# Slot attention of a four-layer kernel: two pairs of sequences in one staggered order, and the gates of the next layer turned at once

## The chip, the cores and the metric

The kernel runs on the 8 cores of one Trainium2 chip (two dies, cores 0 to 3 and 4 to 7). Every core runs the same program on its own 4 of the 32 sequences, and no core talks to another. The metric is the device time in microseconds of the slowest core, the median over several executions. One execution was profiled. Each core has five engines with a queue of instructions each: TensorE (PE, its weight loads are PEld), VectorE (DVE), ScalarE (ACT), GpSimd (POOL) and SyncE (SP), which here only issues transfers. An engine takes its instructions strictly in the order of the program and waits at semaphores for the others.

## The reference

Four layers, each a cross attention and a feed-forward part, on x of 32 x 128 tokens x 128 features, with a context of 77 keys for each sequence. Every part is `x = x + part(layernorm(x), ...)`. The change touches mostly the third attention, a slot attention with three iterations, and the part behind it, a mixture of eight experts of which two are kept:

```python
Pn = rmsnorm(P, input_norm_w); k_proj = Pn @ Wk.T; v_proj = Pn @ Wv.T
for _ in range(NUM_ITERS):                     # 3
    sn = rmsnorm(slots, slot_norm_w)
    q_proj = sn @ Wq.T
    scores = jnp.einsum('bkd,bmd->bkm', q_proj, k_proj) * SCALE
    attn = jax.nn.softmax(scores, axis=-2)     # over the slots
    attn = attn / (jnp.sum(attn, axis=-1, keepdims=True) + EPS)
    updates = jnp.einsum('bkm,bmd->bkd', attn, v_proj)
    slots = gru_cell(updates, slots, gru_wih, gru_whh, gru_bih, gru_bhh)
# gru_cell: r, z = sigmoids of sums of two products, n = tanh(xn + r * hn),
#           result (1.0 - z) * n + z * h

logits = jnp.einsum('bsd,ed->bse', x, gate_w) + gate_b      # 8 experts, top 2 kept
gate_score = jax.nn.softmax(logits, axis=-1)
expert_out = jnp.einsum('bsd,edo->bseo', x, expert_w) + expert_b
out = jnp.einsum('bseo,bse->bso', expert_out, gate_score)
```

`slots` is here layernorm(x) of 128 tokens, `P` the context of 77 keys.

## The kernel before, in words

The kernel is written engine by engine. It is a list of phases (`build`, at the end of the kernel), and for every engine a program goes through the phases and writes that engine's instructions in order; what ties the engines together are semaphores, which count up once for every step and pair. The four sequences of a core are two pairs, `PAIRS` (u or g is 0 or 1), and nearly every tile of a pair has 2 x 128 = 256 columns. All arithmetic of TensorE here is f32; such a matmul shows in the profile as two passes, so "x2" is one matmul of 256 columns.

What sets the order of the work is the order in which the code calls the step functions, for each engine apart. Nothing is reordered by a scheduler.

**Slot attention** (`SlotAttention`, and `SlotsContext` for keys and values). For one pair, an iteration is a chain of steps that goes from engine to engine. With h the state of the slots, turned so that features lie on partitions:

- ACT squares h (`square_h`), PE sums the squares of each token with a column of 1/128 (`mean_squares`), DVE adds epsilon (`add_eps`, L2010), POOL raises to the power -1/2 (L2112), PE spreads the result over the 77 key partitions (`spread_rms`, L1848). Beside it PE makes the queries (L1826), ACT takes them (L1947), PE makes the scores (L1856), ACT takes these (L1952).
- DVE multiplies the scores by the spread factors (`factors`, L2017) and finds the least of each row (`offsets`), ACT takes the exponentials with their sums (`exps`, L1963), DVE inverts the sums and scales (`shares`, L2034), PE multiplies with the values (`updates`, L1865). The values have one more column, of ones, so that the sum over keys comes out too. DVE adds epsilon to that sum (`shift_sums`, L2041), inverts it (L2046) and scales (`mix`, L2051). PE turns the update (L1873), ACT takes it (L1970).
- The gated unit: PE adds W_ih times the update onto W_hh times h for the reset gate (`gate_r`, L1879) and for the keep gate (`gate_z`, L1887), and makes the new state's part (`new_state`, L1883). ACT takes tanh (L1974, L1980), DVE forms the argument of the last tanh (`reset` L2059, `drive` L2067), ACT takes it (`new_tanh`, L1986), DVE ends with `keep` (L2073), `change` (L2080) and `next_h` (L2086), with a factor that POOL makes (L2118).

Before the change the loop runs over steps and inside over the two pairs, so that on every engine pair 1 follows right behind pair 0 at each step. `keep_clock` (L230) issues matmuls on a tile of zeros whose result nobody reads: 3, 4, 2 and 10 of them ahead of the first iteration and 14 at the end of each. Keys and values of the context are made ahead of the first iteration (`make_k`, `make_v`), each in the same bank of PSUM, and so one after the other.

**Gated mixture** (`GatedFFN`). PE makes the logits (L2199), DVE finds the two largest and the gates, PE makes each token's eight expert outputs (L2211). DVE adds experts 0 to 3 to x one by one (L2327); ACT scales experts 4 to 7 into `mixed` (L2268), POOL sums these for sequences 0 to 2 (L2366, L2370), and for sequence 3, and POOL's sum of sequence 2, PE adds them up in PSUM by matmuls with the identity (`add_up`, L2238). The gates are turned, four transposes of 8 columns (L2218), ACT takes them (L2283), and four matmuls add the experts' biases (L2225). At the end DVE adds the PSUM sum to x (`add`, L303) and goes on to the next layer norm.

## Time and profile before

| | |
|---|---|
| runs | 207.32, 207.42, 233.25 us; median 207.42 |
| the profiled execution's own time | 207.11 us |
| its span, slowest core | 205.3 us (cores 205.0 to 205.3) |
| busy share of the span | PE 93%, PEld 74%, DVE 68%, ACT 52%, POOL 25% |
| granted TensorE clock, mean of each core | 0.997 to 1.000 |
| chain that ended last, by engine | PE 65%, DVE 20%, ACT 5%, issue 4%, POOL 4% |

The span is the time from the first to the last instruction on a core; the time of the run is 1.8 us more. The busy share is an average over all phases. By the order of time the phases are: first attention with trees (to about 70 us), second attention (to 99 us), expert mixture (to 124.8 us), slot attention (to 169.1 us), gated mixture (to 185.4 us), third attention, and the last feed-forward part. The chain is the work that ended last, followed back from the end; what is on it in a phase says which engine's queue or which hand-over bounds that phase.

### The profile page before, as it was taken

What the parts mean: (1) busy time and instruction counts of PE and PEld (TensorE: products, weight loads), DVE (VectorE), ACT (ScalarE), POOL (GpSimd) and SP (SyncE); (2) the same over time, 40 slices, a digit from 0 to 9 for tenths busy, and PEclk for the clock granted to TensorE, in tenths of its full rate; (3) what the DMA queues carried; (4) which work ended last, traced back from release to release, by engine and by line L of the source; (5) the groups of instructions that cost most, each with busy time, mean ns of one, the idle gap of its engine ahead of it and who ended that gap; (6) DMA issues with size and microseconds to landing.
All of it is one profiled execution on the core that took longest, in us unless ns stands there. A gap on an engine that the chain in (4) does not pass through costs nothing.

```text
span 205.3 us, 3573 instructions; the slowest of 8 cores (205.0 to 205.3 us)
## 1 busy us (share of the span) xinstructions
PE 190.6 (93%) x1164; PEld 151.2 (74%) x1164; DVE 139.8 (68%) x481; ACT 107.4 (52%) x288; POOL 52.2 (25%) x102
## 2 busy tenths in 40 slices
PE   7789998999999978999989999999999998999993
PEld 5568888778888767878866656967878677467773
DVE  2596667596788799887588684357656685786723
ACT  2566657744445845557567513566655641361341
POOL 8354451010010033742010011202203017273120
PEclk9999999999999999999999999999999999999999
DMA  5951995000000000000000000000000000000001
GB/s 104 288 160 33 283 324 186 8 0 0 0 3 0 2 0 3 2 2 0 3 0 2 0 0 3 0 0 0 3 0 2 2 3 0 0 0 3 2 0 51
DMA packets 4546, 7.55 MB, mean 37 GB/s; under 512 B 1763, under 2 KB 3555, under 8 KB 4144
## 3 DMA queue, kind: packets, MB, share of 16 engines
q1 hardware_dynamic: 4528, 7.33, 12.2%
q8 instruction: 9, 0.15, 0.3%
q14 instruction: 9, 0.07, 0.1%
HBM read 6.71 MB, written 0.26 MB: 34 GB/s over the span
## 4 chain that ended last, share of the span: by engine, by line
PE 65%; DVE 20%; ACT 5%; issue 4%; POOL 4%; POOLq 0%; DVEq 0%; ACTq 0%
PE bank L1116 7%; PE bank L1135 6%; PE bank L684 6%; PE bank L851 5%; PE bank L1492 4%; PE bank L821 3%; ACT slots_powers L1963 3%; PE bank L1462 2%; PE bank L2211 2%; PE bank L230 2%; PE bank L277 2%; PE bank L1126 2%; DVE xn L268 2%; PE bank L1826 2%; DVE head_below L706 2%
## 5 line engine op out<-in xcount | busy, mean ns | idle before, releaser
L230 PE MATMUL bank<-idle 128*128 128x256 bf16 x181 | 24.4, 284 | 1.0 <-POOL rms_eps L377 1.0
L255 POOL TENSOR_TENSOR ln_shifted_var<-ln_mean_var,ln_eps 128x2 f32<-128x2 f32 x16 | 3.2, 202 | 72.8 <-DVE ln_mean_var L249 71.4
L230 PEld LDWEIGHTS bank<-idle 128*128 128x128 bf16 x181 | 18.3, 102 | 4.6 <-POOL rms_eps L377 1.0
L1187 ACT ACTIVATE wide<-bank,w_tree_in 128x256 f32<-128x256 f32 (+1 forms) x32 | 13.5, 470 | 13.3 <-DVE tree_decide L1221 13.3
L684 PE MATMUL bank<-x_own_kT,head_qT 128*128 128x308 f32 x64 | 19.4, 427 | 0.9 <-DVE head_below L729 0.6
L951 ACT COPY head_powersT<-bank 128x384 f32<-128x384 f32 (+1 forms) x32 | 13.5, 433 | 12.5 <-PE bank L821 10.1
L851 PE MATMUL bank<-x_placed_v,head_powersT 128*128 128x36 f32 (+1 forms) x140 | 18.2, 269 | 0.0
L851 PEld LDWEIGHTS bank<-x_placed_v,head_powersT 128*128 128x128 f32 (+1 forms) x140 | 17.7, 191 | 0.4
L1116 PE MATMUL bank<-xnT,w_tree_in 128*128 128x256 f32 (+1 forms) x64 | 17.1, 384 | 0.0
L1135 PE MATMUL bank<-wide,w_tree_out 128*128 128x256 f32 (+1 forms) x64 | 16.5, 379 | 0.0
L1232 DVE SCALAR_TENSOR_TENSOR wide<-bank,w_tree_in,wide 128x256 f32<-128x256 f32 (+1 forms) x32 | 14.1, 479 | 1.3 <-PE bank L1126 0.6
L821 PE MATMUL bank<-w_first,head_powers 128*128 128x128 f32 (+1 forms) x70 | 12.3, 280 | 2.0 <-issue 1.1
L684 PEld LDWEIGHTS bank<-x_own_kT,head_qT 128*128 128x128 f32 x64 | 11.1, 190 | 4.0 <-issue 1.3
L268 DVE TENSOR_SCALAR xn<-x_stream,ln_mean_var,ln_rstd 128x128 f32<-128x128 f32 x32 | 9.5, 340 | 5.2 <-POOL ln_rstd L260 5.2
L1116 PEld LDWEIGHTS bank<-xnT,w_tree_in 128*128 128x128 f32 (+1 forms) x64 | 11.4, 189 | 2.3 <-ACT wide L1187 1.0
L1135 PEld LDWEIGHTS bank<-wide,w_tree_out 128*128 128x128 f32 (+1 forms) x64 | 10.9, 190 | 1.0
L821 PEld LDWEIGHTS bank<-w_first,head_powers 128*128 128x128 f32 (+1 forms) x70 | 8.4, 147 | 4.4 <-ACT head_powers L940 1.5
L1221 DVE TENSOR_SCALAR tree_decide<-bank,w_tree_in 128x256 bf16<-128x256 f32 x16 | 7.7, 479 | 5.8 <-PE bank L1116 5.8
L260 POOL TENSOR_TENSOR ln_rstd<-ln_shifted_var,minus_half 128x2 f32<-128x2 f32 x16 | 11.2, 697 | 1.3
L940 ACT ACTIVATE head_powers<-head_below 128x616 f32<-128x616 f32 x14 | 10.1, 721 | 1.7 <-DVE head_below L722 1.0
L1492 PE MATMUL bank<-wide,w_moe 128*128 128x256 f32 x36 | 9.8, 394 | 0.3 <-DVE wide L1619 0.3
L725 DVE TENSOR_REDUCE head_largest<-bank 128x8 f32<-128x616 f32 x8 | 6.4, 798 | 5.2 <-PE bank L684 5.2
(275 smaller groups left out, 423.9 us busy)
## 6 DMA issues: line engine op xcount, KB each, us to landing
w_moe<-in_moe SPq DMA_DIRECT2D x1, 1184.0 KB, 11.5
w_tree_in<-in_tree_in SPq DMA_DIRECT2D x1, 1029.0 KB, 9.5
w_tree_out<-in_tree_out SPq DMA_DIRECT2D x1, 1024.0 KB, 6.2
w_gated<-in_gated SPq DMA_DIRECT2D x1, 584.0 KB, 12.4
w_slots<-in_slots SPq DMA_DIRECT2D x1, 580.0 KB, 7.2
w_masks<-in_masks SPq DMA_DIRECT2D x1, 335.8 KB, 9.9
w_x<-in_x SPq DMA_DIRECT2D x1, 323.5 KB, 6.5
x_stream<-in_x SPq DMA_DIRECT2D x2, 128.0 KB, 4.0
```

What stands on the lines that cost most here:

```text
L230: self.nc.tensor.matmul(self.bank[:, bank, cols(0)], self.idle[:, :], self.idle[:, 0:1].broadcast_to([128, PAIR * TOK]), start=True, stop= ...
L260: self.nc.gpsimd.tensor_tensor(out=self.rstd[:, seqs(g)], in0=self.shifted[:, seqs(g)], in1=self.minus_half[:, seqs(g)], op=ALU.pow).then_ ...
L268: last = self.nc.vector.tensor_scalar(self.xn[:, j, :], self.x[:, j, :], self.mean_var[:, j, 0:1], self.rstd[:, j:j + 1], ALU.subtract, AL ...
L684: last = chip.nc.tensor.matmul(chip.bank[:, self.SCORES + quad, 0:QUAD * KEYS], buf.qT[:, quad, seq(j)], self.context.own_kT[:, j, :, :] . ...
L821: last = nc.tensor.transpose(bank[0:m, self.TURNED + g, at * TOK:(at + 1) * TOK], powers[:, 128 * c:128 * c + m], chip.ident[:, :])
L851: last = nc.tensor.matmul(bank[:, self.SUMS, to:to + self.WIDTH].rearrange("p (h d) -> p h d", d=HEAD_DIM + 1), buf.powersT[0:m, part, at ...
L951: nc.scalar.copy(buf.powersT[:, q % QUADS, 0:size], bank[:, self.TURNED + g, 0:size])\
L1116: nc.tensor.matmul(bank[0:m, self.IN + k % self.IN_BANKS, cols(0)], w_in[:, at:at + m], chip.xnT[:, cols(g)], start=True, stop=True)\
L1135: nc.tensor.matmul(bank[:, self.OUT[g], cols(0)], w_out[0:m, t, c, :], self.masked[0:m, k % self.BUFFERS, cols(g)], start=(k % self.PER == ...
L1187: nc.scalar.activation(self.act_of[0:m, k % self.BUFFERS, cols(g)], bank[0:m, self.IN + k % self.IN_BANKS, cols(0)], ACT.Silu, bias=b_in[0 ...
L1232: nc.vector.scalar_tensor_tensor(out=self.masked[0:m, k % self.BUFFERS, cols(g)], in0=bank[0:m, self.COUNT + c, cols(0)], scalar=target[0: ...
L1492: nc.tensor.matmul(bank[:, self.OUT[g], cols(0)], w["w_down"][:, k, :], self.units[:, k, cols(g)], start=(n == 0), stop=(n == self.C - 1))\
```

## The change

1. **One staggered order for each engine.** The loops over steps and pairs in slot attention are replaced, for PE, ACT, DVE and POOL alike, by one list per iteration in which pair 1 is some steps behind pair 0. The tail of pair 1's iteration (`tanh_z`, `new_tanh`, `keep`, `change`, `next_h`) now stands inside the next iteration of pair 0. The first `hidden_new`, formerly in the middle, is PE's second step.
2. **Beginning.** Pair 0 starts before keys and values are made; these are made inside its first iteration, the values in a bank of their own (5). x3's masks (`x3.prepare`, four DVE instructions) move from the start of slot attention into the expert mixture, and that mixture turns its second result into bank 7 instead of 1.
3. **Epsilon by the matmul.** `values` and `powers` get a 78th row, so that the sum that `updates` makes already holds epsilon; `shift_sums` goes. POOL fills the new rows with three more memsets, at the place where it filled the ones.
4. **No filler inside slot attention.** `keep_clock` of 3, 4, 2, 10 and three times 14 go; 2 and 10 come at the end, and the 26 ahead of the gated mixture become 14.
5. **End.** DVE adds pair 0's result to x while pair 1 still ends its last iteration.
6. **Gated mixture.** One transpose of 128 x 32 gates takes the place of four of 128 x 8, the bias matrix becomes block diagonal (32 x 512, 192 KB more to load), and two matmuls of 256 columns take the place of four of 128. Experts 2 and 3 of sequence 3 go from DVE to ACT, and PE adds six instead of four terms up for that sequence.

On PE, from the middle to the end of an iteration. The rows are, in order, the updates, the hidden parts of the gates (`slots_h`), the turned update and the products with W_ih (`slots_update`). Before:

```order
L1865 MATMUL bank<-slots_v,slots_powers 128x129 x4
L1873 MATMUL bank<-w_first,slots_mixed 128x128 x2
L1842 MATMUL bank<-slots_h,w_slots 128x256
L1873 MATMUL bank<-w_first,slots_mixed 128x128 x2
L1879 MATMUL bank<-slots_update,w_slots 128x256
L1842 MATMUL bank<-slots_h,w_slots 128x256
L1879 MATMUL bank<-slots_update,w_slots 128x256
L1883 MATMUL bank<-slots_update,w_slots 128x256
L1887 MATMUL bank<-slots_update,w_slots 128x256
```

And now:

```order
L1872 MATMUL bank<-slots_v,slots_powers 128x129 x2
L1839 MATMUL bank<-slots_h,w_slots 128x256
L1849 MATMUL bank<-slots_h,w_slots 128x256 x2
L1880 MATMUL bank<-w_first,slots_mixed 128x128 x2
L1872 MATMUL bank<-slots_v,slots_powers 128x129 x2
L1886 MATMUL bank<-slots_update,w_slots 128x256
L1894 MATMUL bank<-slots_update,w_slots 128x256
L1890 MATMUL bank<-slots_update,w_slots 128x256
L1880 MATMUL bank<-w_first,slots_mixed 128x128 x2
L1886 MATMUL bank<-slots_update,w_slots 128x256
```

The updates of pair 1 (the second L1872) now stand ahead of pair 0's reset gate (the first L1886), and pair 0's three products (L1886, L1894, L1890) stand ahead of the turning of pair 1's update (the second L1880).

On DVE, where one iteration ends and the next begins. Before, the last operations of both pairs stand together and ahead of both `add_eps` (L2010):

```order
L2059 SCALAR_TENSOR_TENSOR slots_new<-wide,slots_half_hidden 128x256 x2
L2067 TENSOR_TENSOR slots_new<-slots_new,bank 128x256 x2
L2073 SCALAR_TENSOR_TENSOR slots_keep<-wide,slots_h 128x256
L2080 TENSOR_TENSOR slots_new<-slots_new,wide 128x256
L2073 SCALAR_TENSOR_TENSOR slots_keep<-wide,slots_h 128x256
L2086 SCALAR_TENSOR_TENSOR slots_h<-slots_keep,slots_new 128x256
L2080 TENSOR_TENSOR slots_new<-slots_new,wide 128x256
L2086 SCALAR_TENSOR_TENSOR slots_h<-slots_keep,slots_new 128x256
L2010 TENSOR_SCALAR slots_energy<-bank 128x2 x2
```

And now, with L2048 as `add_eps`, L2106 as `keep`, L2113 as `change` and L2119 as `next_h`:

```order
L2106 SCALAR_TENSOR_TENSOR slots_keep<-wide,slots_h 128x256
L2113 TENSOR_TENSOR slots_new<-slots_new,wide 128x256
L2119 SCALAR_TENSOR_TENSOR slots_h<-slots_keep,slots_new 128x256
L2092 SCALAR_TENSOR_TENSOR slots_new<-wide,slots_half_hidden 128x256
L2100 TENSOR_TENSOR slots_new<-slots_new,bank 128x256
L2048 TENSOR_SCALAR slots_energy<-bank 128x2
L2106 SCALAR_TENSOR_TENSOR slots_keep<-wide,slots_h 128x256
L2113 TENSOR_TENSOR slots_new<-slots_new,wide 128x256
L2119 SCALAR_TENSOR_TENSOR slots_h<-slots_keep,slots_new 128x256
L2055 TENSOR_TENSOR slots_scores<-slots_scores,bank 77x256
```

The first three rows end pair 0's iteration; pair 1's three (the second L2106 to L2119) now stand behind pair 0's first operation of the next iteration (L2048).

On PE, the end of the gated mixture. Before:

```order
L2218 MATMUL bank<-w_first,gated_gate 8x128 x4
L2211 MATMUL bank<-w_gated,xnT 128x512 x2
L2225 MATMUL bank<-w_gated,gated_gateT 128x128 x4
L2211 MATMUL bank<-w_gated,xnT 128x512
L2211 MATMUL bank<-w_gated,xnT 128x256 x2
L2238 MATMUL bank<-wide,w_first 128x128 x5
```

And now:

```order
L2285 MATMUL bank<-w_first,gated_gate 32x128
L2279 MATMUL bank<-w_gated,xnT 128x512 x2
L2294 MATMUL bank<-w_gated,gated_gateT 128x256 x2
L2279 MATMUL bank<-w_gated,xnT 128x512
L2279 MATMUL bank<-w_gated,xnT 128x256 x2
L2321 MATMUL bank<-wide,w_first 128x128
L2300 MATMUL bank<-wide,w_first 128x128 x6
```

Three transposes are gone and the biases take two matmuls; seven instead of five matmuls with the identity stand at the end.

The diff, cut to what the text speaks of:

```diff
-    UP, SPREAD, ROUTE, PARTS, OUT, BACK = 0, 2, 4, 5, (6, 7), (0, 1)
+    UP, SPREAD, ROUTE, PARTS, OUT, BACK = 0, 2, 4, 5, (6, 7), (0, 7)
...
         self.share_out(dve, step, 1)
+        self.after.x3.prepare(dve)
         weigh(1, 0)
...
     def aside_gpsimd(self, pool):
         nc, chip = self.chip.nc, self.chip
         nc.gpsimd.memset(self.mean_col[:, :], 1.0 / DIM).then_inc(self.consts, 1)
+        pool.wait_ge(self.consts, 1)
+        nc.gpsimd.memset(self.v[64:, :, 0:DIM], 0.0).then_inc(self.consts, 1)
+        pool.wait_ge(self.consts, 2)
         nc.gpsimd.memset(self.v[:, :, DIM], 1.0).then_inc(self.consts, 1)
+        for u, powers in enumerate(self.powers):
+            pool.wait_ge(self.consts, 3 + u)
+            nc.gpsimd.memset(powers[64:, :], RMS_EPS).then_inc(self.consts, 1)
...
-        chip.keep_clock(pe, 3, 5)
-        ctx.make_k(pe)
-        chip.keep_clock(pe, 4, 5)
-        ctx.make_v(pe)
-        chip.keep_clock(pe, 2, 5)
-        chip.turn(pe, self.p, 1, TURN[1])
...
-        chip.keep_clock(pe, 10, 5)
         for it in range(SLOT_ITERS):
-            for steps in ((queries, mean_squares), (scores, spread_rms), (hidden_r,),
-                          (hidden_new,), (updates,)):
-                for u in PAIRS:
-                    for step in steps:
-                        step(it, u)
+            queries(it, 0)
+            hidden_new(it, 0)
+            mean_squares(it, 0)
+            if it == 0:
+                ctx.make_k(pe)
+                ctx.make_v(pe)
+                pe.wait_ge(ctx.taken, 2)
+            scores(it, 0)
+            hidden_r(it, 0)
+            if it == 0:
+                chip.turn(pe, self.p, 1, TURN[1])
+            spread_rms(it, 0)
+            if it == 0:
+                pe.wait_ge(ctx.v_ready, 1)
+            queries(it, 1)
+            mean_squares(it, 1)
+            scores(it, 1)
+            hidden_new(it, 1)
+            spread_rms(it, 1)
+            updates(it, 0)
+            hidden_r(it, 1)
+            hidden_z(it, 1)
+            hidden_z(it, 0)
             turn_updates(it, 0)
-            hidden_z(it, 0)
+            updates(it, 1)
+            gate_r(it, 0)
+            gate_z(it, 0)
+            new_state(it, 0)
             turn_updates(it, 1)
-            gate_r(it, 0)
-            hidden_z(it, 1)
             gate_r(it, 1)
-            for u in PAIRS:
-                new_state(it, u)
-                gate_z(it, u)
-
-            chip.keep_clock(pe, 14, 6)
-        for u in PAIRS:
-            turn_out(u)
+            gate_z(it, 1)
+            new_state(it, 1)
+        chip.keep_clock(pe, 2, 1)
+        turn_out(0)
+        chip.keep_clock(pe, 10, 1)
+        turn_out(1)
...
+            square_h(it, 0)
+            if it == 0:
+                ctx.take_unit(act)
+            else:
+                tanh_z(it - 1, 1)
+            take_q(it, 0)
+            if it == 0:
+                take_hidden(it, 0)
+                ctx.take_k(act)
+                ctx.take_v(act)
+            else:
+                new_tanh(it - 1, 1)
+            take_scores(it, 0)
+            if it == 0:
+                self.take_turned(act, 1)
+            square_h(it, 1)
...
-        def shift_sums(it, u):
-            dve.wait_ge(self.updates_made, nth(it, u))
-            nc.vector.tensor_scalar(self.inverse[u][:, :], raw(u)[:, :, DIM], RMS_EPS, None,
-                                    ALU.add).then_inc(self.summed, 1)
...
+        keep(last, 1)
+        dve.wait_ge(self.out_turned, nth(0, 0))
+        x = chip.x[:, seqs(0), :]
+        nc.vector.tensor_tensor(out=x, in0=by_seq(bank(0, 3)), in1=x, op=ALU.add)\
+            .then_inc(chip.updated, 1)
+        change(last, 1)
+        next_h(last, 1)
...
-        chip.keep_clock(pe, chip.BETWEEN, 4)
+        chip.keep_clock(pe, 14, 1)
...
-        add_up(2, self.HALF, self.HALF + 1)
-        add_up(3, self.HALF, GATED)
+        pe.wait_ge(self.halved, 3 * PAIR + 3)
+        nc.tensor.matmul(self.sum_of(2), chip.ident[:, :], self.mixed[:, 2, 0, :], start=False,
+                         stop=False)
+        for a in range(self.HALF + 2):
+            add_up(3, a, a == self.HALF + 1)
...
+        for e in (2, 3):
+            act.wait_ge(self.y_ready, self.y_made(3, e))
+            nc.scalar.activation(self.mixed[:, SEQS, e - 2, :], self.place(3, e), ACT.Identity,
+                                 scale=self.gate[:, 3, e:e + 1]).then_inc(self.by_scalar, 1)
```

## Rows read from the trace of the kernel before

**Rows 1.** The chain of waits in order of time, slot attention: start us, duration us, engine, what.

```profile
142.15 0.70 PE bank L1826 x2
155.24 0.70 PE bank L1826 x2
```

**Rows 2.** Busy us by engine, clock, DMA in a stretch: all; filler (PE, PEld); core 2's end.

```profile
142.15:155.24 13.09, 12.77 (x78) 10.34 (x79) 8.53 (x27) 8.11 (x25) 2.21 (x4) 1.00 0.00 1
142.15:155.24 13.09, 1.72 (x14) 1.36 (x14) 1.00 0.00 1
195.00:205.00 10.00, 6.32 (x47) 5.44 (x45) 2.94 (x10) 3.12 (x8) 0.90 (x2) 0.94 0.09 26
```

**Rows 3.** Timeline, second iteration: start us, duration us, engine, line, what.

```profile
141.68 0.41 DVE L2086 SCALAR_TENSOR_TENSOR slots_h<-slots_keep,slots_new 128x256 f32<-128x256 f32 x1
143.24 0.16 DVE L2010 TENSOR_SCALAR slots_energy<-bank 128x2 f32<-128x2 f32 x1 [0.35 <-PE bank L1819]
145.13 0.42 DVE L2017 TENSOR_TENSOR slots_scores<-slots_scores,bank 77x256 f32<-77x256 f32 x1 [0.85 <-PE bank L1848]
147.61 0.71 PE L1865 MATMUL bank<-slots_v,slots_powers 77*128 77x129 f32 x4
149.23 0.44 PE L1873 MATMUL bank<-w_first,slots_mixed 128*128 128x128 f32 x2
150.38 0.60 PE L1879 MATMUL bank<-slots_update,w_slots 128*128 128x256 f32 x2
151.02 0.47 ACT L1974 ACTIVATE wide<-bank,slots_half_b 128x256 f32<-128x256 f32 x1
151.68 0.59 PE L1883 MATMUL bank<-slots_update,w_slots 128*128 128x256 f32 x2
152.73 0.87 DVE L2067 TENSOR_TENSOR slots_new<-slots_new,bank 128x256 f32<-128x256 f32 x2
153.18 0.51 ACT L1986 ACTIVATE slots_new<-slots_new,w_slots 128x256 f32<-128x256 f32 x1
153.51 0.46 DVE L2073 SCALAR_TENSOR_TENSOR slots_keep<-wide,slots_h 128x256 f32<-128x256 f32 x1
153.90 0.41 DVE L2080 TENSOR_TENSOR slots_new<-slots_new,wide 128x256 f32<-128x256 f32 x1
```

**Rows 4.** Timeline: pair 0's first state; pair 1's first, and behind iterations one and three.

```profile
124.16 0.38 ACT L1930 COPY slots_h<-bank 128x256 f32<-128x256 f32 x1
128.24 0.37 ACT L1930 COPY slots_h<-bank 128x256 f32<-128x256 f32 x1 [0.32 <-PE bank L277]
142.47 0.42 DVE L2086 SCALAR_TENSOR_TENSOR slots_h<-slots_keep,slots_new 128x256 f32<-128x256 f32 x1
168.65 0.42 DVE L2086 SCALAR_TENSOR_TENSOR slots_h<-slots_keep,slots_new 128x256 f32<-128x256 f32 x1
```

**Rows 5.** Timeline: the end of slot attention and the gated mixture.

```profile
169.40 3.05 PE L230 MATMUL bank<-idle 128*128 128x256 bf16 x26
170.13 0.39 DVE L303 TENSOR_TENSOR x_stream<-bank,x_stream 128x256 f32<-128x256 f32 x1
173.22 0.58 PE L2199 MATMUL bank<-w_gated,xnT 128*128 128x8 f32 x4 [0.55 <-ACT xnT L2274]
183.02 0.45 POOL L2370 TENSOR_TENSOR wide<-wide 128x128 f32<-128x128 f32 x1
183.53 1.38 PE L2238 MATMUL bank<-wide,w_first 128*128 128x128 f32 x10
185.01 0.42 DVE L303 TENSOR_TENSOR x_stream<-bank,x_stream 128x256 f32<-128x256 f32 x1
```

**Rows 6.** Timeline rows with their idle time before, and a transfer from the page.

```profile
71.74 0.20 POOL L1753 TENSOR_TENSOR slots_ctx_energy<-slots_ctx_energy,rms_eps 77x4 f32<-77x4 f32 x1 [10.77 <-ACT slots_ctx_squares L1685]
118.30 1.28 DVE L1619 TENSOR_TENSOR wide<-wide,bank 128x512 f32<-128x512 f32 x2 [1.84 <-PE bank L1481]
w_gated<-in_gated SPq DMA_DIRECT2D x1, 584.0 KB, 12.4
```

192 lines of the change are left out of this document (106 added, 86 removed).

## The prediction, made before the changed kernel was run

> **What bounds the kernel now.** I read the profile in this order. The table of cores says that all eight end within 0.3 us of each other, so one core's trace speaks for all. The chain of waits, in order of time, then says what each phase hangs on. In slot attention it is no single engine: it goes from PE to ACT, DVE, POOL and back, and its first step returns after 13.09 us, twice [rows 1]. The busy time of exactly such an iteration is the next view: PE 12.77 us, but 1.72 of that is filler, so 11.05 us are useful, and DVE and ACT have 8.5 and 8.1 us [rows 2]. No engine is full; two chains of dependent steps, one for each pair, share them. The timeline of one iteration gives the price of every step [rows 3]. Last I looked at how pair 1 starts and ends [rows 4], since the phase ends with pair 1, and at the path behind it [rows 5].
>
> **One iteration in the new order.** A pair alone would need the sum of its own steps. I walk it with the rows of the second iteration, pair 0, whose state was ready at 141.68 + 0.41 = 142.09 [rows 3].
> (a) State ready to `factors`, through squares, mean, power and spreading: 145.13 - 142.09 = 3.04.
> (b) `factors` to `updates`: 147.61 - 145.13 = 2.48.
> (c) `updates` to the turning: 149.23 - 147.61 = 1.62, less 0.20 for `shift_sums`, which goes (0.16 like L2010, also a sum of 128 x 2, and a hand-over of 0.04): 1.42. The turning takes 0.44, a hand-over 0.04, ACT's taking 0.37, as its other copies of 256 columns [rows 4], and 0.15 pass between ACT's end and `gate_r`, until PE has loaded weights: 2.42.
> (d) `gate_r` to the next state: 151.02 - 150.38 = 0.64 to tanh, its 0.47 and a hand-over of 0.04 to `reset`, another 0.47 to `drive` (half of 0.87, and the hand-over), 153.18 - 152.73 = 0.45 to the last tanh, 0.54 to `change`, 0.45 to `next_h`, 0.41 for it: 3.47.
> The sum is 3.04 + 2.48 + 2.42 + 3.47 = 11.41 us. That is the floor.
>
> The new orders tie the pairs together at two places, and there I expect the bound. On PE pair 0's `gate_r` is queued behind pair 1's `updates`. On DVE pair 1's `keep`, `change` and `next_h` are queued behind pair 0's `add_eps` of the next iteration. So the cycle runs: pair 1's state to `factors` 3.04 (a), to `updates` 2.48 (b); PE's four passes of `updates`, of 0.11 to 0.14 each (ten such passes took 1.38, [rows 5]), 0.46, until `gate_r` of pair 0; 3.47 to pair 0's state (d); from there to its `add_eps` 143.24 - 142.09 = 1.15, and 0.43 more for the `hidden_new` that now stands between (a matmul of 256 columns comes every (151.68 - 150.38) / 3 = 0.43 [rows 3]); `add_eps` 0.16, `keep` 153.90 - 153.51 = 0.39, hand-over and `change` 0.45, `next_h` 0.41. Together 3.04 + 2.48 + 0.46 + 3.47 + 1.58 + 1.41 = 12.44 us against 13.09: 0.65 less.
>
> **First iteration.** Before, pair 1's state is ready at 128.24 + 0.37 = 128.61 and again at 142.47 + 0.42 = 142.89 [rows 4]; ten fillers and pair 0's queries stood ahead of it. Now pair 0 begins at 124.16 + 0.38, 124.6 with the hand-over, but this leads to nothing at the end, since the cycle above ends with pair 1. The turning of pair 1's x now stands on PE behind seven steps: 0.1 to load, queries and `hidden_new` 0.86, squares 0.4, keys 0.52 (308 columns at 0.43 for 256), values 0.88 (eight passes of 0.11), scores 0.45, `hidden_r` 0.43. That is 3.6 us, to 128.2, where x would be there before 128; with 0.9 for turning and taking pair 1's state is ready near 129.1. With 12.44 it is at 141.5, which gains 1.35.
>
> **Last iteration.** No next iteration of pair 0 stands in the way. Pair 1 takes 3.04 + 2.48, then PE does its `updates` (0.46) and three products of pair 0 (1.30) ahead of turning pair 1's update, 1.76 in all, 0.34 later than the 1.42 of (c). So 3.04 + 2.48 + 2.42 + 0.34 + 3.47 = 11.75 us, and before 13.09: 1.35 less. Slot attention thus ends near 165.7 instead of 168.65 + 0.42 = 169.07 [rows 4]: 1.35 + 0.65 + 1.35 = 3.35 us.
>
> **Between the layers.** DVE's addition for pair 0 no longer stands behind pair 1's `next_h`: the next one starts 0.35 earlier than the 170.13 - 169.07 = 1.06 of before. The 26 fillers, 3.05 us from 169.40 to 172.45, held up the turning; fourteen take 1.65 and end in time. Both together let the logits start about 0.65 earlier than 173.22 - 169.07 = 4.15 [rows 5].
>
> **Gated mixture.** PE's final adding waits for POOL's last sum, which ends at 183.02 + 0.45 = 183.47; PE starts at 183.53 [rows 5]. POOL's work doesn't change, and it hangs on the gates, so one transpose for four and two bias matmuls for four (three passes and about 0.25 us less on PE) end in the wait for POOL: nothing. Behind it stand now fourteen passes instead of ten, 4 x 0.11 = 0.44 more, ahead of DVE's addition at 185.01. Two products fewer on DVE do not help, since its addition waits for PE too. ACT has two more scalings, each at most 0.37 like a copy twice as wide, and they run beside POOL's last sums. So 0.65 - 0.44 = 0.2 remain.
>
> **What costs nothing.** x3's four preparing instructions, about 1 us, lie now in a DVE wait of 1.84 us [rows 6]; without it they would delay the weighing by up to 1 us. POOL's three memsets lie in a wait of 10.77 us [rows 6]. The gates' pack grows by 192 KB on SP's queue, a third of 584 KB that took 12.4 us with others beside it, so up to 4 us later [rows 6]; behind it on that queue are x3's mask, the last layer's weights and the second attention's placed values. By the page's slices nothing is transferred any more from 36 us on, and these are first needed at about 70 us. Without that cover the 4 us would be the price. Bank 7 takes bank 1's place at no cost: it is next written when pair 1's x is turned, which needs the addition that reads it anyway. The removed fillers lie in PE's waits, apart from the places counted.
>
> **The sum.** 3.35 + 0.2 = 3.55 off the profiled execution's own 207.11 (span 205.3): 203.6. The median of the runs is 207.42, 0.3 above; I forecast **203.9 us**, 1.7% less. About 2% is also what a measurement of this kernel tells from no change.
>
> **Rivals.**
> 1. *The pairs bind each other less.* If hand-overs are shorter than the two queues make them, an iteration nears the floor of 11.41: three of them from 129.1 end at 163.3, 2.4 us earlier than 165.7, which is 201.5 us. For it: PE is useful only 11.05 us of an iteration and never waits for long. Against: both queue orders are fixed, and each is met by a row above. Half way it is 202.7. Chance 0.27.
> 2. *The wins are eaten by small waits.* The new order has PE waiting some eight times an iteration, where weights load after the wait: the queries behind such a wait last 0.70 us [rows 1], a prepared matmul of the same size 0.60 [rows 3]. Half of some eight such 0.1 us lie on the cycle: 0.4 x 3 = 1.2, so 205.1; with a slower beginning (0.5) 205.6. Chance 0.2.
> 3. *PE's clock falls, and it is slower than before.* All fillers of the phase go. The clock was 1.00 in the iteration shown, the level of 2.4 GHz, but on core 2 it was 0.94 in the last 10 us, where PE was busy 6.32 us [rows 2]. At the lower level, 1.2 GHz, a matmul takes twice the time, the 11.05 useful us of one iteration become 22, longer than 12.44 by 9.7. It decides from a third of one iteration on (3.5 of 9.7); one whole iteration gives 213 us. Against: useful work is 11.05 of 13.09 = 84% now and would be 11.05 of 12.44 = 89%. The Trainium skill, "TensorE: Matmul & The Clock Gate", section "What's actually happening", says that the throttled state is the default and that activity releases it, so taking away filler is a risk by its rule; that the clock fell only at the end, behind the last dense work, agrees. By that rule alone the time would be this rival's, by the rows my forecast's. Chance 0.06, a sixth of it for a stretch too short to lose 2%.
> 4. *The change does not do what it says*: the stagger could collapse, both pairs in step again. Then only `shift_sums` (3 x 0.2) and the ends count: 206 us. This is within rival 2's side and has 0.03.
>
> **Chances and range.** The forecast itself has 0.44. Faster by over 2% (below 203.3) are rival 1 and the lower part of my own case, 0.27 + 0.1 = 0.37. Slower by over 2% is rival 3 with 0.05. Between them lies 0.58. The range 202.0 to 205.8 leaves out the nearer floor, rival 3 and the end of rival 2, together some 0.2; my own case alone has 203.0 to 204.8, by 0.1 us a step on either side of some nine legs.
>
> **What would show it.** The chain's first step (queries of pair 0) should return after 12.3 to 12.6 us; DVE's `keep` of pair 1 should start right behind `add_eps` of pair 0, and PE's `gate_r` of pair 0 right behind the second `updates`. Pair 1's last `next_h` should end near 165.7, the last additions of the gated mixture start right behind POOL's last sum. An iteration under 11.9 makes rival 1 right; over 12.8 rival 2; a clock under 1.00 inside 124 to 166 rival 3. I am wrong in the gated mixture if its last addition comes less than 15.3 or more than 16.2 us behind slot attention's end (before 185.01 - 169.07 = 15.94, by my sum 15.7).

## The result, and the profile after

The changed kernel takes 204.62 us, median of four runs (204.15 to 205.82), beside 207.56 for the kernel before: a ratio of 0.9871, 95% interval 0.9847 to 0.9894. The 207.56 counts a slow execution of 233.25 us, and the ratio, worked out from the fast ones alone, is therefore not the quotient of the two medians. It says 1.3% less; 203.9 was forecast, with 202.0 to 205.8 as its range. The page of the profiled execution (204.73 us) has these lines for it: span, busy shares, the chain by engine, and what is left of filler.

```profile
span 202.9 us, 3443 instructions; the slowest of 8 cores (201.9 to 202.9 us)
...
PE 185.0 (91%) x1100; PEld 145.6 (72%) x1100; DVE 138.0 (68%) x473; ACT 108.0 (53%) x290; POOL 53.4 (26%) x105
...
PE 61%; DVE 19%; ACT 6%; issue 5%; POOL 4%; DMA 3%; SPq 0%; POOLq 0%; DVEq 0%; ACTq 0%
L230 PE MATMUL bank<-idle 128*128 128x256 bf16 x120 | 17.8, 301 | 1.0 <-POOL rms_eps L377 1.0
```

The chain has a new member, DMA with 3%. It is the start of the slowest core, core 5: PE there waits for the turned context (timeline, start and duration in us).

```profile
7.34 0.76 PE L466 MATMUL bank<-ctxT,w_first 128*128 128x308 f32 x2 [0.76 <-DMA ctxT<-in_ctxT]
```

So the slowest core is not the one to read the change from. The fastest core is: its span is 205.0 or 205.1 us in every execution of the kernel before, and 201.9 or 202.0 in all four of the changed one. By it the change is worth 3.1 us. The slowest core's lag over the fastest was 0.4, 0.7, 1.0 and 2.0 us in these four, and 0.2 to 1.0 for the kernel before. The first experiment below, with the same pack of weights, had 0.2 to 0.4, and the one with the old pack 0.5 to 0.7, so the 192 KB more are not shown to be its cause. What delays the transfer stays open.

Now the phases, on core 5: pair 0's first state, pair 1's behind each iteration, then the first logits and the end of the gated mixture.

```profile
124.82 0.38 ACT L1947 COPY slots_h<-bank 128x256 f32<-128x256 f32 x1
...
141.73 0.42 DVE L2119 SCALAR_TENSOR_TENSOR slots_h<-slots_keep,slots_new 128x256 f32<-128x256 f32 x1
...
154.28 0.42 DVE L2119 SCALAR_TENSOR_TENSOR slots_h<-slots_keep,slots_new 128x256 f32<-128x256 f32 x1
...
166.64 0.43 DVE L2119 SCALAR_TENSOR_TENSOR slots_h<-slots_keep,slots_new 128x256 f32<-128x256 f32 x1
...
170.49 0.58 PE L2267 MATMUL bank<-w_gated,xnT 128*128 128x8 f32 x4 [0.55 <-ACT xnT L2339]
...
180.11 0.46 POOL L2437 TENSOR_TENSOR wide<-wide 128x128 f32<-128x128 f32 x1
...
180.62 0.49 PE L2321 MATMUL bank<-wide,w_first 128*128 128x128 f32 x2 [0.16 <-POOL wide L2437]
...
180.95 1.50 PE L2300 MATMUL bank<-wide,w_first 128*128 128x128 f32 x12
...
182.56 0.42 DVE L303 TENSOR_TENSOR x_stream<-bank,x_stream 128x256 f32<-128x256 f32 x1 [1.16 <-PE bank L2300]
```

Against the rows of before (pair 1's states and the last addition, [rows 4, 5]), each leg counted from the one ahead of it:

| leg, us | before | after | change | forecast |
|---|---|---|---|---|
| pair 0's first state to pair 1's first result | 18.73 | 17.33 | -1.40 | -1.35 |
| second iteration | 13.09 | 12.55 | -0.54 | -0.65 |
| third iteration | 13.09 | 12.37 | -0.72 | -1.35 |
| slot attention's end to the last addition | 15.94 | 15.49 | -0.45 | -0.2 |

They add up to 3.11 us, the 3.1 of the fastest core. Slot attention, from pair 0's first state (start of its copy) to pair 1's last (end of `next_h`), is 42.25 us on every core, 44.91 before; that number is used below.

The two places where the pairs were said to bind each other, second iteration of core 5:

```profile
140.87 0.16 DVE L2048 TENSOR_SCALAR slots_energy<-bank 128x2 f32<-128x2 f32 x1 [0.70 <-PE bank L1826]
...
140.95 0.42 DVE L2106 SCALAR_TENSOR_TENSOR slots_keep<-wide,slots_h 128x256 f32<-128x256 f32 x1
...
141.12 0.81 POOL L2171 TENSOR_TENSOR slots_rms<-slots_energy,minus_half 128x2 f32<-128x2 f32 x1 [0.51 <-DVE slots_energy L2048]
...
141.28 0.42 DVE L2113 TENSOR_TENSOR slots_new<-slots_new,wide 128x256 f32<-128x256 f32 x1
...
141.73 0.42 DVE L2119 SCALAR_TENSOR_TENSOR slots_h<-slots_keep,slots_new 128x256 f32<-128x256 f32 x1
...
141.97 0.66 PE L1855 MATMUL bank<-w_first,slots_rms 128*77 128x128 f32 x4 [0.20 <-POOL slots_rms L2171]
...
142.19 0.42 ACT L1958 ACTIVATE wide<-slots_h 128x256 f32<-128x256 f32 x1 [0.45 <-DVE slots_h L2119]
...
142.47 0.60 PE L1833 MATMUL bank<-slots_h,w_slots 128*128 128x256 f32 x2
...
143.75 0.69 POOL L2171 TENSOR_TENSOR slots_rms<-slots_energy,minus_half 128x2 f32<-128x2 f32 x1 [1.83 <-DVE slots_energy L2048]
...
147.49 0.37 ACT L1987 COPY slots_update<-bank 128x256 f32<-128x256 f32 x1 [0.44 <-PE bank L1880]
...
147.75 0.71 PE L1872 MATMUL bank<-slots_v,slots_powers 78*128 78x129 f32 x4 [0.30 <-DVE slots_powers L2072]
...
148.30 0.60 PE L1886 MATMUL bank<-slots_update,w_slots 128*128 128x256 f32 x2
```

DVE's `keep` of pair 1 starts right behind `add_eps` of pair 0, PE's `gate_r` of pair 0 right behind pair 1's updates, both as foretold. But one row speaks against the first as a bound: pair 1's state is ready at 142.15, ACT squares it at 142.19, and yet PE starts pair 1's queries only at 142.47. They stand behind pair 0's spreading, which came at 141.97, and that waited for POOL. The cycle may thus run through PE's queue and not through DVE's tail. The second place holds pair 0 up as foretold: the turned update that `gate_r` reads is ready at 147.49 + 0.37 = 147.86, and `gate_r` starts at 148.30, behind pair 1's updates, which had waited for DVE.

### The profile page after: what moved, and what is told of

It reads as the page before. It is cut to its first block, busy times and chain, and to the rows that moved or that the text cites. A ratio compares the mean times of both kernels' runs of the same rounds, so it can differ in the third digit from the quotient of the medians.

```text
span 202.9 us, 3443 instructions; the slowest of 8 cores (201.9 to 202.9 us)
## 1 busy us (share of the span) xinstructions
PE 185.0 (91%) x1100; PEld 145.6 (72%) x1100; DVE 138.0 (68%) x473; ACT 108.0 (53%) x290; POOL 53.4 (26%) x105
## 4 chain that ended last, share of the span: by engine, by line
PE 61%; DVE 19%; ACT 6%; issue 5%; POOL 4%; DMA 3%; SPq 0%; POOLq 0%; DVEq 0%; ACTq 0%
PE bank L1116 7%; PE bank L1135 6%; PE bank L684 6%; PE bank L851 5%; PE bank L1492 4%; PE bank L821 3%; DMA ctxT<-in_ctxT 3%; PE bank L1462 2%; PE bank L1126 2%; PE bank L277 2%; PE bank L1833 2%; PE bank L1855 2%; DVE head_below L706 2%; DVE head_largest L711 2%; DVE xn L268 1%
## 5 line engine op out<-in xcount | busy, mean ns | idle before, releaser
L230 PE MATMUL bank<-idle 128*128 128x256 bf16 x120 | 17.8, 301 | 1.0 <-POOL rms_eps L377 1.0
L230 PEld LDWEIGHTS bank<-idle 128*128 128x128 bf16 x120 | 12.8, 108 | 3.7 <-POOL rms_eps L377 1.0
L1462 PE MATMUL bank<-xnT,w_moe 128*128 128x256 f32 x36 | 9.9, 392 | 0.0
```

The source lines that it names most:

```text
L230: self.nc.tensor.matmul(self.bank[:, bank, cols(0)], self.idle[:, :], self.idle[:, 0:1].broadcast_to([128, PAIR * TOK]), start=True, stop= ...
L1462: nc.tensor.matmul(bank[:, self.up_bank(m), cols(0)], w["w_up"][:, self.order[n], :], chip.xnT[:, cols(g)], start=True, stop=True).then_in ...
```

## The experiments

All are single edits of the changed kernel unless said otherwise. The results together (slot attention as above, on the profiled core; the fastest core's span; the ratio to the kernel before in the same session):

| kernel | slot attention | fastest core | time | ratio, 95% interval |
|---|---|---|---|---|
| changed | 42.25 | 201.9 | 204.62 | 0.987 (0.985 to 0.989) |
| squares_first | 41.53 | 201.2 | 203.40 | 0.982 (0.980 to 0.983) |
| keep_early | 42.30 | 201.9 | 204.47 | 0.986 (0.984 to 0.988) |
| gate_r_first | 42.32 | 202.0 | 204.23 | 0.986 (0.984 to 0.988) |
| sums_back | 41.92 | 201.5 | 203.76 | 0.983 (0.981 to 0.985) |
| six_more | 42.23 | 201.9 | 204.15 | 0.985 (0.984 to 0.987) |
| five_more | 41.89 | 201.5 | 203.84 | 0.984 (0.982 to 0.986) |
| gates_old | 42.26 | 201.6 | 204.00 | 0.984 (0.983 to 0.986) |
| no_filler_before | 44.90 to 46.57 | 205.0 | 211.99 | 1.024 (1.016 to 1.031) |
| no_filler_after | 42.26 | 203.8 | 207.68 | 1.002 (1.000 to 1.003) |
| best | 41.08 | 200.5 | 203.02 | 0.979 (0.977 to 0.980) |
| best_new | 41.11 | 200.3 | 202.56 | 0.977 (0.976 to 0.978) |

### What sets the length of an iteration

**squares_first**

```diff
             queries(it, 0)
-            hidden_new(it, 0)
             mean_squares(it, 0)
+            hidden_new(it, 0)
```

> The changed kernel, with PE's hidden_new of pair 0 behind mean_squares instead of ahead of it, nothing else. Theory A (the cycle through both pairs, as in my sum: 0.43 us of it are the hidden_new that stands between pair 0's state and its add_eps): an iteration of the changed kernel, 12.55 us, becomes about 12.15, and from pair 0's first state to pair 1's last, now 42.25 us, 41.4: about 0.8 us less in all. Theory B (PE's queue is full, so that the order inside it does not matter): 12.55 stays and the time is within 0.2 us of the changed kernel's.

41.53 us; pair 0's state returns after 12.18 instead of 12.55. The 0.37 lies near theory A's 0.40, the whole (0.7 less) a little under its 0.8. The order on PE between a state and its `add_eps` is on the cycle, and PE, busy for 91% of an iteration of the changed kernel, is not simply full.

**keep_early**

```diff
+            if it > 0:
+                keep(it - 1, 1)
             add_eps(it, 0)
...
             else:
-                keep(it - 1, 1)
                 change(it - 1, 1)
```

> The changed kernel, with DVE's keep of pair 1 moved ahead of pair 0's add_eps, into DVE's wait of 0.70 us. Theory A (my cycle as I wrote it: pair 1's state is late because keep, change and next_h stand behind add_eps): pair 1's state comes 0.3 to 0.36 us earlier in each iteration, and the period shrinks by as much: 42.25 us become about 41.6. Theory B (pair 1's queries stand in PE's queue behind pair 0's spreading and cannot use an earlier state; that spreading waits for POOL's power, which takes 0.81 us beside DVE's keep and 0.69 without it): pair 1's state comes 0.3 earlier but the period shrinks by 0.12 alone, 42.25 to 42.0.

The timeline of its third iteration, pair 1's tail and what follows on POOL and PE:

```profile
152.97 0.43 DVE L2106 SCALAR_TENSOR_TENSOR slots_keep<-wide,slots_h 128x256 f32<-128x256 f32 x1
153.02 0.64 POOL L2178 TENSOR_SCALAR wide<-wide 128x256 f32<-128x256 f32 x1 [2.42 <-ACT wide L1997]
...
153.77 0.43 DVE L2113 TENSOR_TENSOR slots_new<-slots_new,wide 128x256 f32<-128x256 f32 x1
...
153.93 0.81 POOL L2172 TENSOR_TENSOR slots_rms<-slots_energy,minus_half 128x2 f32<-128x2 f32 x1 [0.27 <-DVE slots_energy L2048]
...
154.23 0.42 DVE L2119 SCALAR_TENSOR_TENSOR slots_h<-slots_keep,slots_new 128x256 f32<-128x256 f32 x1
...
154.80 0.66 PE L1855 MATMUL bank<-w_first,slots_rms 128*77 128x128 f32 x4 [0.21 <-POOL slots_rms L2172]
...
155.29 0.60 PE L1833 MATMUL bank<-slots_h,w_slots 128*128 128x256 f32 x2
```

Pair 1's state now comes 2.53 us behind pair 0's and not 2.85, but the period is 12.57. Its queries start at 155.29, 0.64 us behind the state, right behind pair 0's spreading. So DVE's tail of pair 1 is not on the cycle: theory A falls, and of B the 0.12 fails too, since `change` has moved beside the power, which still takes 0.81.

**gate_r_first**

```diff
-            updates(it, 1)
             gate_r(it, 0)
+            updates(it, 1)
             gate_z(it, 0)
```

> The changed kernel with PE's gate_r of pair 0 ahead of pair 1's updates instead of behind. Theory A (the prediction's: pair 0 is tied to pair 1's updates, 0.46 us of the cycle): the period falls from 12.55 by up to 0.4, 42.25 us become about 41.4. Theory B (PE's queue goes from pair 1's updates through three products of pair 0 to the turning of pair 1 and on to pair 0's next queries; swapping two members makes it no shorter, and updates now wait for ACT's taking): pair 0's gate_r comes 0.4 us earlier, pair 1's updates 0.58 later, the period grows by about 0.1 and the whole by 0.2 to 0.4 us.

42.32 us; the second iteration's period is 12.74, 0.19 longer, where theory B had 0.1; the whole grew by less than its 0.2, since the last iteration came out 0.11 shorter. But the edit does not untie the pairs. PE now stands at pair 0's `gate_r` until 147.38, though the shares of pair 1 that its updates wait for are ready at 147.17, and the updates follow only behind it. Pair 0 then meets the same updates on DVE, where its `reset` (L2092) stands behind pair 1's `mix` (L2084), which reads them:

```profile
147.38 0.70 PE L1886 MATMUL bank<-slots_update,w_slots 128*128 128x256 f32 x2 [0.46 <-ACT slots_update L1987]
...
147.92 0.61 PE L1872 MATMUL bank<-slots_v,slots_powers 78*128 78x129 f32 x4
...
148.77 0.42 DVE L2084 TENSOR_TENSOR slots_mixed<-bank,slots_inverse 128x256 f32<-128x256 f32 x1
149.11 0.42 DVE L2092 SCALAR_TENSOR_TENSOR slots_new<-wide,slots_half_hidden 128x256 f32<-128x256 f32 x1
```

Counted from pair 0's spreading, its `gate_r` comes 0.39 earlier than in the changed kernel and its `reset` 0.20 later. So the run shows that this swap does not pay; what pair 0 would gain without the tie, it does not show.

**sums_back**

```diff
-            nc.vector.reciprocal(self.inverse[u][:, :], raw(u)[:, :, DIM])\
+            nc.vector.tensor_scalar(self.inverse[u][:, :], raw(u)[:, :, DIM], 0.0, None,
+                                    ALU.add).then_inc(self.summed, 1)
+            dve.wait_ge(self.summed, nth(it, u))
+            nc.vector.reciprocal(self.inverse[u][:, :], self.inverse[u][:, :])\
```

> The changed kernel with one DVE operation of 128 x 2 back ahead of the inversion of the sums, for each pair and iteration, as shift_sums was (it adds 0 instead of epsilon). Theory A (my sum: 0.20 us of each iteration on the path from updates to the turning): the path of pair 1 grows by 0.2 in each iteration and the time by 0.6 us. Theory B (the turning of pair 1 stands in PE's queue behind the three products of pair 0, which end 0.4 us after the mixed update is ready; only what is over that counts): below 0.2 us in all, apart from a shift of DVE's stall by six instructions and less.

With the operation back the period stays 12.55, and the kernel is even faster, by the same 0.35 us as five_more, because its four more DVE instructions ahead of the third iteration move the stall described next. Beside five_more (41.89) the six operations on DVE cost 0.03 us together. Pair 1's mixed update waits for PE's queue anyway.

Together, and as the chain of waits of the changed kernel has it: the cycle runs from pair 0's state through queries, `hidden_new`, squares, POOL's power and spreading, then down PE's queue to pair 1's queries, scores and updates, and on through pair 0's products. From there two ways lead to pair 0's next queries, through pair 0's own state (ready at 151.85) and through the turning and the products of pair 1 in PE's queue; the queries start at 151.91, right behind the last product of pair 1, which PE started at 151.41. The chain names the second way, but the two are within some 0.1 us of each other, and no run tells them apart.

### A stall that goes by DVE's instruction number

In the changed kernel DVE's `factors` of pair 1 starts at 145.27 in the second iteration and at 158.16 in the third, 12.89 later where all else comes 12.54 later. The chain of waits of core 5 has this there (DVEq is DVE's sequencer with a semaphore wait; "issue" is time for which it shows no reason):

```profile
157.71 0.03 issue
157.74 0.02 DVEq L2054
157.76 0.40 issue
158.16 0.43 DVE slots_scores L2055
```

**six_more** and **five_more** put tiny memsets (0.06 us) into an earlier DVE wait, six of them or five:

```diff
                 chip.normalise(dve, self.p, 1)
+                for _ in range(6):
+                    chip.settle()
             else:
```

> The changed kernel with six more DVE memsets of 128 x 1 (0.06 us each) in DVE's wait of 1.55 us in the first iteration, so that every later DVE instruction has a number that is six higher. In the third iteration of the changed kernel DVE's factors of pair 1 start 0.34 us later than in the second, and DVE waits there for nothing that the trace shows. Theory A (the stall belongs to a place in DVE's stream of instructions, and with six more it falls into a wait for PE): factors of pair 1 come at the same distance in all iterations, and pair 1's last state 0.34 us earlier: 42.25 to 41.9. Theory B (it belongs to what the step waits for, or to the third iteration): it stays at 42.25.

> The changed kernel with five more DVE memsets (not six) at the same place. With six the stall of 0.35 us moved by six instructions, to pair 0's factors of the third iteration, which wait for PE, and the wait did not hide it. Theory A (at one number in DVE's stream the next instruction comes 0.35 us late; where a semaphore wait stands ahead of it this adds up, where an instruction of 0.42 us is still being worked on it is hidden): with five the place is pair 0's offsets, right behind factors of 0.42 us, as it is in the kernel before, and the stall is gone: 42.25 us become 41.9. Theory B (it is there wherever the place lies): offsets or what follows start 0.35 late, 42.2 to 42.3.

With six, the stall stands ahead of pair 0's `factors`, six instructions earlier in the program (semaphore waits of their own counted); the row says 0.93 of waiting, where the same instruction has 0.58 with five:

```profile
155.10 0.42 DVE L2055 TENSOR_TENSOR slots_scores<-slots_scores,bank 77x256 f32<-77x256 f32 x1 [0.93 <-PE bank L1855]
155.55 0.42 DVE L2061 TENSOR_REDUCE slots_offset<-slots_scores 77x2 f32<-77x256 f32 x1
```

With five it has gone, and `offsets`, now at the number in question, follows as closely as ever:

```profile
154.45 0.42 DVE L2055 TENSOR_TENSOR slots_scores<-slots_scores,bank 77x256 f32<-77x256 f32 x1 [0.58 <-PE bank L1855]
154.90 0.42 DVE L2061 TENSOR_REDUCE slots_offset<-slots_scores 77x2 f32<-77x256 f32 x1
```

So the stall sits at one number in DVE's stream. Behind a semaphore wait it adds 0.35 us; behind an instruction of 0.42 us it is hidden. The fetching of instructions goes by that number too: a transfer of the kind "instruction" lies at 158.8 us in the changed kernel, at 155.6 with six and at 155.4 with five, each time 0.5 to 0.8 us behind the start of the instruction with that number (158.16, 155.10, 154.90). The Trainium skill ("Runtime: NRT & Kernel Launch", section "Instruction fetch mechanics") says that an engine fetches its program in blocks while it works, and that crossing into a block is mostly hidden; if it is this, it was hidden here behind work and not behind a wait. But the transfer comes when the stall is over, so it did not bring what DVE was waiting for. That the place moves with the number is shown, the cause is not.

### What the filler did

**no_filler_before** is the kernel before without this line:

```diff
-            chip.keep_clock(pe, 14, 6)
```

> The kernel before without the fourteen filler matmuls behind each of the three iterations, nothing else. Theory A (as the prediction had it: they lie in PE's wait for pair 0's next state, and useful work holds the clock): the period stays at 13.09 us within 0.05, the clock at 1.00, the time within 0.2 us. Theory B (filler keeps the clock): granted clock below 1.00 in the iterations and over 3 us more. Theory C (filler is in the way of the next queries): up to 0.1 us less for each iteration, 0.3 in all.

In the profiled execution three cores keep 205.0 or 205.1 us and five end after 206.5 to 208.7; which ones changes (core 3 has 205.1 in it and 211.2 in another). Stretches of core 3 (us, then busy us by engine, granted clock, DMA), which ended after 205.1:

```profile
140.00:143.00 3.00, 1.33 (x9) 0.90 (x8) 2.66 (x7) 1.88 (x5) 0.82 (x2) 1.00 0.00 0
143.00:146.00 3.00, 3.00 (x26) 2.89 (x26) 1.35 (x5) 1.70 (x6) 1.39 (x2) 1.00 0.02 5
```

And of core 4, which ended after 208.7:

```profile
140.00:143.00 3.00, 1.33 (x8) 0.78 (x7) 2.88 (x8) 1.88 (x6) 0.82 (x2) 1.00 0.00 0
143.00:146.00 3.00, 3.00 (x17) 2.91 (x17) 0.32 (x2) 1.42 (x4) 1.40 (x2) 0.59 0.02 5
```

The same hole in PE's work, and behind it 0.59 on one core and 1.00 on the other. Slot attention takes 44.90 us on core 3, as with the filler, and 46.57 on core 4. So the fillers are in nobody's way (C falls) and do lie in a wait, as A had it, but the clock needs them: B. It also says that taking filler away brings nothing by itself in the old order. No run keeps the filler in the new order, so what it would cost there is open.

**no_filler_after** is the changed kernel without its last 26 fillers:

```diff
-        chip.keep_clock(pe, 2, 1)
         turn_out(0)
-        chip.keep_clock(pe, 10, 1)
         turn_out(1)
...
-        chip.keep_clock(pe, 14, 1)
```

> The changed kernel without its last twelve fillers at the end of slot attention and without the fourteen ahead of the gated mixture; nothing else. Taking 42 fillers out of the kernel before let the clock fall on some cores, to 0.59 in 3 us right behind a stretch in which PE was busy 1.33 of 3 us. Here PE's holes are between pair 1's last products (164.9) and the turning of the next norm (169.5). Theory A (a stretch with PE mostly idle lets the clock fall, wherever it lies): below 1.00 on some cores behind 169, and 0.7 to 2 us more for the slowest core. Theory B (what is idle there is too short, or the time before it dense enough): clock 1.00, the span of the undisturbed core 201.9 and the time within 0.2 us of the changed kernel's.

```profile
140.00:164.00 24.00, 21.39 (x124) 16.76 (x123) 14.95 (x46) 14.96 (x46) 4.44 (x8) 1.00 0.01 1
164.00:167.00 3.00, 1.12 (x7) 0.51 (x5) 2.86 (x10) 1.10 (x3) 0.41 (x1) 1.00 0.00 0
167.00:170.00 3.00, 0.86 (x4) 0.29 (x2) 2.27 (x15) 0.16 (x1) 2.14 (x7) 0.51 0.00 0
170.00:173.00 3.00, 2.64 (x8) 2.01 (x9) 0.27 (x2) 0.59 (x2) 2.43 (x4) 0.50 0.00 0
```

This is core 4. Through 24 us of iterations without any filler, PE busy 21.39 with useful work, the clock is 1.00, and slot attention takes 42.26 us: the staggered order holds the clock by itself. Behind six microseconds with PE busy for 1.6 to 2.0 of them the clock is at the lower of its two levels, 1.2 GHz: from 170 to 173 us it is 0.50 on all eight cores (means of 0.973 to 0.983 over the whole). The fastest core's span is 1.9 us longer, the time 3.1 (207.68 against 204.62). The 26 fillers that were kept are worth as much, by the time, as the whole change; which of them it takes was not tried.

### The gated mixture

**gates_old** takes the edits to the gated mixture and its pack back (part 6 of the change), and nothing else.

> The changed kernel with the gated mixture and its pack of weights as before: four transposes, four bias matmuls, experts 2 and 3 of sequence 3 on DVE, five matmuls with the identity at the end; the order of slot attention and the fillers stay as changed. Theory A (my sum: only the passes behind POOL's last sum count, fourteen against ten): the last addition comes 0.3 to 0.45 us earlier behind slot attention's end than the 15.49 us of the changed kernel, so about 15.1, and the time is 0.3 to 0.45 us less. Theory B (the fewer transposes, bias matmuls and DVE products pay): 15.7 to 15.9, and 0.2 to 0.4 us more. A third part of it: if the 192 KB more to load are what makes the slowest core start its work up to 0.7 us later than the others, the spread of the cores shrinks from 1.0 to the 0.3 us of before, and another 0.5 us go.

The last addition comes 15.23 us behind slot attention's end, and the fastest core ends 0.3 us earlier: on its own the new mixture costs 0.26. Two things make this up. PE's last additions take 1.38 instead of 180.95 + 1.50 - 180.62 = 1.83 us, 0.45 less. Against it POOL's last sum comes 0.19 later. About half of that goes with ACT's copy of the turned gates, which stands ahead of its next scalings and has eight rows of 512: POOL's fifth sum starts 11.07 behind slot attention's end and not 10.98. The other half is POOL's last sum but one, which takes 0.72 instead of 0.63; why, no run shows.

```profile
176.09 0.56 ACT L2350 COPY gated_gateT<-bank 8x512 f32<-8x512 f32 x1
...
180.40 1.38 PE L2305 MATMUL bank<-wide,w_first 128*128 128x128 f32 x10
```

where the changed kernel has 32 rows of 128:

```profile
176.48 0.24 ACT L2348 COPY gated_gateT<-bank 32x128 f32<-32x128 f32 x1
```

The 192 KB more show no price in any run.

### The gains together

**best** has squares_first, five_more and gates_old, and this:

```diff
             scores(it, 0)
-            hidden_r(it, 0)
...
             queries(it, 1)
             mean_squares(it, 1)
+            hidden_r(it, 0)
             scores(it, 1)
```

> What the runs so far gave, put together: the changed kernel's slot attention with PE's hidden_new of pair 0 behind mean_squares, hidden_r of pair 0 moved from behind pair 0's scores to behind pair 1's mean_squares, and the five DVE memsets; the gated mixture and its pack as before. If the gains add (0.72 us by hidden_new, 0.36 by the stall, 0.28 by the gated mixture; hidden_r, 0.43 us of PE ahead of pair 0's spreading, brings up to 0.3 more), pair 0's first state to pair 1's last is 40.9 to 41.2 us instead of 42.25, the undisturbed core's span 200.3 to 200.6 us instead of 201.9, and the time about 202.4, over 2% less than before. Rival: the next tie takes over (DVE's tail of pair 1 behind add_eps, or the updates), hidden_r brings nothing and half of the 0.72 goes: 201.0 for the span, 203.1 for the time.

41.08 us and 200.5: squares_first and the stall add up (41.53 - 0.35 = 41.18), `hidden_r` brings 0.1, all of it in the first iteration (period 12.22), and not the 0.3 that was possible. The time is 203.02, not the 202.4 expected, with the slowest core 0.5 to 0.8 us behind the fastest. That is 2.1% less than before, with an interval that just includes 2%.

**best_new** keeps the new mixture and moves PE's first four additions for sequence 3:

```diff
+        for a in range(self.HALF):
+            add_up(3, a)
         pe.wait_ge(self.halved, 3 * PAIR + 3)
...
-        for a in range(self.HALF + 2):
+        for a in range(self.HALF, self.HALF + 2):
             add_up(3, a, a == self.HALF + 1)
```

> As the combined kernel before, but with the changed gated mixture and its pack instead of the old one, and there PE's first four additions for sequence 3 moved ahead of its wait for POOL's last sum (they need only what ACT has scaled by then). In the changed kernel PE's fourteen passes start at 180.62, behind that sum, and end at 182.45; ACT's last scaling ends at 181.30. Theory A (the fourteen passes are what the new mixture loses; the smaller copy of the gates by ACT, 0.24 us instead of 0.56, is what it wins): eight passes go ahead of the sum, the rest ends behind ACT's last scaling, at about 181.7, so the last addition starts 14.8 to 14.9 us behind slot attention's end instead of 15.49 (and 15.23 with the old mixture); span of the undisturbed core 200.1 to 200.2 us, time about 0.35 us below the combined kernel's. Rival (PE in its order has no time for them earlier, since its expert products end just ahead of POOL's last sum): 15.2 to 15.5, span 200.5 to 200.8.

```profile
178.44 1.05 PE L2302 MATMUL bank<-wide,w_first 128*128 128x128 f32 x8
...
179.33 0.39 PE L2325 MATMUL bank<-wide,w_first 128*128 128x128 f32 x2
...
179.55 0.61 PE L2302 MATMUL bank<-wide,w_first 128*128 128x128 f32 x4
...
180.27 0.42 DVE L303 TENSOR_TENSOR x_stream<-bank,x_stream 128x256 f32<-128x256 f32 x1 [0.72 <-PE bank L2302]
```

Eight passes now run beside POOL and ACT; the addition comes 15.08 behind slot attention's end (15.49 and 15.23 before), between A (14.8 to 14.9) and its rival (from 15.2). With 202.56 us, a ratio of 0.977 (0.976 to 0.978), it takes 2.3% less than the kernel before and some 1% less than the changed one, and its fastest core 1.6 us less than that of the changed one.

## Why the prediction was right, and where it was not

- **Time and sign.** 203.9 forecast, 204.62 measured; 3.55 us less by the sum, 3.1 on the fastest core, 2.4 in the profiled execution, since one core started late. That lag was in no term and no rival. The terms erred both ways: too much was expected of the two last iterations (0.11 and 0.63 us), too little of the first (0.05) and of what follows slot attention (0.25).
- **First iteration, -1.35.** -1.40. Pair 1's state was ready 4.96 us behind the start of pair 0's copy (forecast 4.94), and again 12.37 later (forecast 12.44). Right.
- **Second iteration, 12.44.** 12.55. The number was near, the reason only half right. The step that failed is the tie on DVE: an earlier tail of pair 1 left the period at 12.57 (keep_early). What binds in its place is PE's queue, where pair 1's queries stand behind pair 0's spreading: 1.60 us from pair 0's `add_eps` to these queries (140.87 to 142.47), where the sum had 1.41 from it to pair 1's state. The sign that was to show the tie, `keep` right behind `add_eps`, came all the same, since the order of the queue gives it whether it binds or not. The leg from pair 0's state to its `add_eps`, 1.58 with `hidden_new` in it, was confirmed (squares_first, -0.37 for each iteration). The tie on PE is there as rows, pair 0's `gate_r` 0.44 us behind its input, but the one run on it only moved it (gate_r_first), so its price was argued and not shown. From pair 0's `add_eps` to pair 1's `factors` the sum had 1.41 + 3.04 = 4.45, and the trace has 145.27 - 140.87 = 4.40 by another way; that these agree is luck.
- **`shift_sums`, 0.20 an iteration.** Nothing (sums_back, 0.03 for all three). It stood in the floor of 11.41 and in rival 4; the forecast itself did not use it, as leg (c) is not in the cycle of 12.44, and in the last iteration PE's 1.76 us took the place of its 1.42. There PE's queue was the later of the two, as the run has it.
- **Third iteration, 11.75.** 12.37, the largest miss: 0.35 are the stall (five_more, 12.00 without it), and the leg (d) from `gate_r` to the state took 3.74 instead of 3.47, with 0.70 for a matmul whose weights load behind a wait where I had taken a prepared one of 0.60, and DVE's `reset` of pair 1 behind pair 0's `next_h`. No term had the stall.
- **Between the layers, -0.65.** -0.73: the logits start at 170.49, 3.42 us behind the end, before 4.15 [rows 5]. Near.
- **Gated mixture, +0.44 and nothing else.** +0.26. Four passes cost 0.45 as said; that the rest ends in the wait for POOL was wrong, since POOL's last sum itself comes 0.19 earlier with the new mixture, about half of it by ACT's smaller copy.
- **What costs nothing.** No run takes the masks or the memsets back, and the legs of the table leave nothing over for them; the 192 KB had no price in gates_old.
- **Rivals.** 1 did not come: the period is over 11.9. Of 2 a part came, not as small waits all over but as the stall and a leg that was priced too low. 3 did not come, with a clock of 0.997 to 1.000, and the argument was right for the iterations (89% useful, clock 1.00). But "the removed fillers lie in PE's waits, apart from the places counted" said less than it should: those waits were closed by the stagger. Without it, taking the 42 fillers out of the iterations costs 2.4% (no_filler_before), and the end of the phase was one small edit away from 3 us (no_filler_after). The Trainium skill, "TensorE: Matmul & The Clock Gate", section "What's actually happening", says that the throttled state is the default and that activity releases it, so that taking filler away would be a risk; the runs agree in the two places where PE had a hole, and not where the pairs fill each other's waits.

## What to carry to other kernels

When two chains share in-order queues, an equal sum of durations does not show that a tie binds: look whether what waits behind it starts at once when it is released, and if not, what stands ahead of it in its own queue. An edit that swaps two members of a queue is no test of a tie until the other queues have been read too: the same tie may stand in one of them. A step that only needs to be somewhere (a product wanted much later) goes behind the step that starts the longest chain. Filler may be dropped where another chain's work takes its place, not merely because it lies in a wait; the clock of each core behind the hole shows it.

## What the runs showed of the hardware

- DVE lost 0.35 us at one number of its instruction stream, hidden behind 0.42 us of work (five_more) and not behind a wait for a semaphore (the changed kernel, six_more).
- POOL's power of 128 x 2 took 0.69 us for pair 1, with nothing of that kind beside it, and 0.81 beside `keep` or `change`, DVE instructions of 0.42 with both inputs in SBUF, and this stood on the path of pair 0; POOL's `half_of_rest` of 128 x 256 took 0.64 beside `keep` (keep_early) and 0.41 alone. The Trainium skill, "SBUF — State Buffer", section "Who interferes with whom", says that a DVE instruction with two SBUF inputs contends with a GpSimd instruction that reads SBUF, and calls their shared port pair an exclusive lock. The contention agrees. A lock held for the whole of the power does not: `change` would have to wait for its end at 141.93, and in the changed kernel it starts at 141.28 and takes 0.42. The price was 0.1 to 0.2 us, paid by POOL.
- After the same hole in PE's work, busy 1.33 of 3 us, some cores of a chip fell to the lower clock and others not, so that one execution had spans of 205.0 to 208.7 us (no_filler_before). After a longer one, busy 1.6 to 2.0 of 6 us, all eight did (no_filler_after).
